# Attention scores from two float32r parts, two heads at a time on the row halves of TensorE's array

**Profiler page.** How to read it: one execution, slowest core, us unless ns; L and a number is a source line. 1 busy time by engine, 2 the same in 40 slices (tenths; PEclk the granted TensorE clock), 3 DMA queues, 4 the chain that set the end, 5 groups by cost and what they waited for, 6 DMA issues and landing times.

```text
span 4141.0 us, 78186 instructions
## 1 busy us (share of the span) xinstructions
PE 3957.9 (96%) x25984; PEld 2144.0 (52%) x25984; DVE 1871.2 (45%) x5500; ACT 2512.1 (61%) x3297; POOL 494.8 (12%) x357
## 2 busy tenths in 40 slices
PE   5999999999999999999999999999999999999996
PEld 3455555555554555555555545555545555545543
DVE  3354444444444444445444444544444444444433
ACT  0666666665666665666656566656566655666672
POOL 1111011111011110111110111110111101111100
PEclk6999999999999999999999999999999999999996
DMA  3322323232323232322223232323232223232220
GB/s 81 63 65 59 63 58 67 56 70 54 68 51 74 56 70 54 69 50 68 62 55 63 54 70 56 73 52 67 52 73 56 67 57 67 52 72 58 50 44 13
DMA packets 153753, 249.45 MB, mean 60 GB/s; under 512 B 24891, under 2 KB 127593, under 8 KB 153205
## 3 DMA queue, kind: packets, MB, share of 16 engines
q1 hardware_dynamic: 153204, 242.51, 27.9%
HBM read 163.01 MB, written 80.65 MB: 59 GB/s over the span
## 4 chain that ended last, share of the span: by engine, by line
PE 94%; issue 2%; ACT 2%; DVE 1%; SPq 0%; DMA 0%; POOL 0%; POOLq 0%; DVEq 0%; ACTq 0%
PE ps_o L500 27%; PE ps_s L484 27%; PE ps_a L380 8%; PE ps_a L399 7%; PE ps_c L425 4%; PE ps_a L383 4%; PE ps_a L413 3%; PE ps_c L438 2%; PE ps_c L471 2%; PE ps_c L458 2%; PE ps_c L432 2%; PE ps_a L392 1%; ACT probs L574 1%; PE ps_c L448 1%; PE ps_c L442 1%
## 5 line engine op out<-in xcount | busy, mean ns | idle before, releaser
L574 ACT ACTIVATE probs<-ps_s 115x808 f32<-115x808 f32 (+1 forms) x2688 | 2202.2, 842 | 1303.8 <-PE ps_s L484 1300.6
L484 PE MATMUL ps_s<-Qs,Ks 98*115 98x404 bf16 (+1 forms) x5376 | 1400.9, 356 | 93.5 <-issue 74.3
L500 PE MATMUL ps_o<-probs,v 115*17 115x404 f32 (+1 forms) x10752 | 1231.2, 528 | 0.9 <-ACT probs L574 0.9
L484 PEld LDWEIGHTS ps_s<-Qs,Ks 98*115 98x115 bf16 (+1 forms) x5376 | 606.5, 135 | 900.6 <-issue 551.5
L500 PEld LDWEIGHTS ps_o<-probs,v 115*17 115x17 f32 (+1 forms) x10752 | 181.4, 96 | 433.2 <-issue 413.2
L380 PE MATMUL ps_a<-w_conv_sb,xa_sb 128*108 128x192 f32 (+1 forms) x1792 | 360.4, 347 | 26.8 <-DVE h L697 18.4
L380 PEld LDWEIGHTS ps_a<-w_conv_sb,xa_sb 128*108 128x108 f32 (+1 forms) x1792 | 305.0, 181 | 104.0 <-DVE h L697 62.3
L399 PE MATMUL ps_a<-xnT,w_qk_sb 96*128 96x404 f32 x768 | 314.0, 532 | 4.5 <-ACT f L591 3.5
L1035 POOL TENSOR_TENSOR parts<-r,const 128x808 bf16<-128x808 f32 x96 | 168.6, 1756 | 1180.2 <-DVE r L715 1180.2
L711 DVE CAST parts<-f 128x404 bf16<-128x404 f32 x192 | 99.6, 519 | 428.8 <-ACT f L591 428.8
L1024 POOL TENSOR_TENSOR ve<-mv,const 117x7 f32<-117x7 f32 x32 | 6.7, 208 | 2104.2 <-DVE mv L767 2104.2
(11 more groups left out here) (119 smaller groups left out, 3405.4 us busy)
## 6 DMA issues: line engine op xcount, KB each, us to landing
scr_parts<-parts SPq DMA_DIRECT2D x96, 606.0 KB, 3.0
Qs<-scr_parts SPq DMA_DIRECT2D x576, 101.0 KB, 3.8
Ks<-scr_parts SPq DMA_DIRECT2D x576, 101.0 KB, 4.9
xa_sb<-in_x SPq DMA_DIRECT2D x32, 756.0 KB, 4.8
out<-y SPq DMA_DIRECT2D x32, 486.0 KB
xb_sb<-in_x SPq DMA_DIRECT2D x64, 189.0 KB, 5.1
out<-y SPq DMA_DIRECT2D x32, 60.8 KB
scr_shift<-in_no_shift SPq DMA_DIRECT2D x32, 37.9 KB, 2.2
```

The costliest lines, as they stand in the source:

```text
L484: last = mm(ps_s[0:rows(tile), n % 2, hf, 0:HF], Ks[:, (half + g) % 2, j, TS * tile:TS * tile + rows(tile)], Qs[:, (half + g) % 2, j, hf * ...
L500: last = mm(ps_o[32 * j:32 * j + HD + 1, hf, 0:HF], v[0:m, half, tile, 4 * g + j], probs[0:m, (half + unit) % 2, j, hf * HF:hf * HF + HF], ...
L574: nc.scalar.activation(probs[0:m, (half + unit) % 2, j].rearrange("p (a n) -> p a n", a=2), ps_s[0:m, n % 2, :, 0:HF], ACT.Exp).then_inc(s ...
```

**Starting point.**

- time, median of 3 runs: 4133.57 us (4121.15 to 4134.81)
- span of the profiled execution: 4141.0 us
- TensorE matmuls busy: 3957.9 us, 96%
- TensorE weight loads busy: 2144.0 us, 52%
- ScalarE busy: 2512.1 us, 61%
- VectorE busy: 1871.2 us, 45%
- GpSimd busy: 494.8 us, 12%
- mean granted TensorE clock: 0.948 of full speed

**Reference program.**

```python
h = tok(x)                                    # 16x16 patches, stride 8: 729 tokens + cls, 192 channels
h = concatenate([h, txt], axis=1)             # + 77 text tokens: N = 807
h = h + attention(layernorm(h))               # 12 heads of 16 channels
h = h + soft_moe(layernorm(h))                # 8 experts x 4 slots

# attention
q, k, v = split(x @ qkv_w.T + qkv_b)
attn = softmax(einsum('bhnd,bhmd->bhnm', q, k) * hd ** -0.5)
out = einsum('bhnm,bhmd->bhnd', attn, v)
return out @ proj_w.T + proj_b
```

**Patch.** Q and K are split into two float32r parts (a rounded one and the rest, both by VectorE) and loaded as 48 rows, three products of parts, and two shift rows. Two neighbouring heads lie on rows 0 to 49 and 64 to 113. A quarter computes one half of the queries for two heads, one matmul on each row half of the array, each into its own bank. ScalarE's exponential keeps its size and writes one half of the columns of two heads; the matmuls with V may start after two quarters of a unit instead of four. GpSimd's part of the split is gone.

```diff
-KB = 6
+KB = 3
 KR = KB * HD
 KS = KR + 2
...
-Q_PARTS = (0, 0, 1, 1, 0, 2)
-K_PARTS = (0, 1, 0, 1, 2, 0)
+ROWS = 64
+Q_PARTS = (0, 1, 0)
+K_PARTS = (0, 0, 1)
...
-        parts = sb("parts", [128, 2, 3, NP], BF16)
-
-        Qs = sb("Qs", [KS, 2, 4, NP], BF16)
-        Ks = sb("Ks", [KS, 2, 4, NP], BF16)
+        parts = sb("parts", [128, 2, 2, NP], F32R)
+
+        Qs = sb("Qs", [128, 2, 2, NP], F32R)
+        Ks = sb("Ks", [128, 2, 2, NP], F32R)
...
                 for first, dst, which in ((0, Qs, Q_PARTS), (D, Ks, K_PARTS)):
-                    src = scr_parts[first:first + D].rearrange("(h d) s n -> d h s n", d=HD)
-                    for b, part in enumerate(which):
-                        sp.dma_start(dst[HD * b:HD * b + HD, half], src[:, 4 * g:4 * g + 4, part])\
-                            .then_inc(sem[signal], 16)
+                    src = scr_parts[first:first + D].rearrange("(g p r d) s n -> d g p r s n", p=2, r=2, d=HD)
+                    for r in range(2):
+                        for b, part in enumerate(which):
+                            sp.dma_start(dst[ROWS * r + HD * b:ROWS * r + HD * b + HD, half].bitcast(F32), src[:, g, :, r, part])\
+                                .then_inc(sem[signal], 16)
...
-                for hf in range(2):
-                    last = mm(ps_s[0:rows(tile), n % 2, hf, 0:HF],
-                              Ks[:, (half + g) % 2, j, TS * tile:TS * tile + rows(tile)],
-                              Qs[:, (half + g) % 2, j, hf * HF:hf * HF + HF], start=True, stop=True)
+                hf, p = divmod(j, 2)
+                for r in range(2):
+                    last = mm(ps_s[0:rows(tile), n % 2, r, 0:HF],
+                              Ks[ROWS * r:ROWS * r + KS, (half + g) % 2, p, TS * tile:TS * tile + rows(tile)],
+                              Qs[ROWS * r:ROWS * r + KS, (half + g) % 2, p, hf * HF:hf * HF + HF],
+                              start=True, stop=True)
                 last.then_inc(sem["s_filled"], 1)
...
-                if hf == 0:
-                    pe.wait_ge(sem["exp_done"], upto("exp_done", b, 4 * unit + 4))
-                    if unit == 0:
-                        pe.wait_ge(sem["a_drained"], upto("a_drained", b, a_nth["v", 3]))
+                pe.wait_ge(sem["exp_done"], upto("exp_done", b, 4 * unit + 2 * hf + 2))
+                if hf == 0 and unit == 0:
+                    pe.wait_ge(sem["a_drained"], upto("a_drained", b, a_nth["v", 3]))
...
-                nc.scalar.activation(probs[0:m, (half + unit) % 2, j].rearrange("p (a n) -> p a n", a=2),
+                hf, p = divmod(j, 2)
+                nc.scalar.activation(probs[0:m, (half + unit) % 2, 2 * p:2 * p + 2, hf * HF:hf * HF + HF],
                                      ps_s[0:m, n % 2, :, 0:HF], ACT.Exp).then_inc(sem["exp_done"], 1)
...
-                    V.tensor_tensor(r[:, buf, cols], f[:, buf, cols], parts[:, buf, 0, cols], ALU.subtract)\
-                        .then_inc(sem["r_ready"], 1)
+                    V.tensor_tensor(parts[:, buf, 1, cols], f[:, buf, cols], parts[:, buf, 0, cols], ALU.subtract)\
+                        .then_inc(sem["lo_ready"], 1)
...
-            def split(a, c, half):
-
-                pool.wait_ge(sem["r_ready"], upto("r_ready", a, 2 * c + 2))
-                buf = (half + c) % 2
-                G_.tensor_tensor(parts[:, buf, 1], r[:, buf], const[:, 6, 0:1].to_broadcast([128, NP]), ALU.add)\
-                    .then_inc(sem["mid_ready"], 1)
-                pool.wait_ge(sem["mid_ready"], upto("mid_ready", a, c + 1))
-                G_.tensor_tensor(parts[:, buf, 2], r[:, buf], parts[:, buf, 1], ALU.subtract)\
-                    .then_inc(sem["parts_ready"], 1)
```

More of the change, by code:

```diff
@@ L28 @@
 F32 = mybir.dt.float32
-BF16 = mybir.dt.bfloat16
+F32R = mybir.dt.float32r
 C, IMG, P, S, D = 3, 224, 16, 8, 192
@@ L67 @@
     flag_seen=3, ln1_pool=2, xn_ready=1,
-    hi_ready=6, r_ready=6, mid_ready=3, parts_ready=3, parts_written_0=16, parts_written_1=16, parts_written_2=16,
+    hi_ready=6, lo_ready=6, parts_written_0=16, parts_written_1=16, parts_written_2=16,
     group_loaded_0=192, group_loaded_1=192, group_loaded_2=192, m_loaded=384, shift_written=16,
-    shift_loaded_0=16, shift_loaded_1=16, shift_loaded_2=16, s_filled=84, exp_done=84, pv_done=42,
+    shift_loaded_0=32, shift_loaded_1=32, shift_loaded_2=32, s_filled=84, exp_done=84, pv_done=42,
     o_copied=6, o_bcast=6, o_guess=6, o_chain=7, o_ready=3,
@@ L134, in early_fusion @@
         f = sb("f", [128, 2, NP])
-        r = sb("r", [128, 2, NP])
-        parts = sb("parts", [128, 2, 3, NP], BF16)
-        Qs = sb("Qs", [KS, 2, 4, NP], BF16)
-        Ks = sb("Ks", [KS, 2, 4, NP], BF16)
+        parts = sb("parts", [128, 2, 2, NP], F32R)
+        Qs = sb("Qs", [128, 2, 2, NP], F32R)
+        Ks = sb("Ks", [128, 2, 2, NP], F32R)
         v = sb("v", [TL, 2, NT, NH, HD + 1])
@@ L148, in early_fusion @@
         neg = sb("neg", [NH, NP])
-        shift = sb("shift", [NH, 2, NP], BF16)
+        shift = sb("shift", [NH, 2, NP], F32R)
+        no_shift = sb("no_shift", [NH, 2, NP])
         probs = sb("probs", [TL, 2, 4, NP])
@@ L266, in write_parts @@
                         sp.wait_ge(sem["group_loaded_2"], upto("group_loaded_2", a, 0))
-                    sp.wait_ge(sem["parts_ready"], upto("parts_ready", a, c + 1))
-                    sp.dma_start(scr_parts[128 * c:128 * c + 128], parts[:, (half + c) % 2])\
+                    sp.wait_ge(sem["lo_ready"], upto("lo_ready", a, 2 * c + 2))
+                    sp.dma_start(scr_parts[128 * c:128 * c + 128], parts[:, (half + c) % 2].bitcast(F32))\
                         .then_inc(sem[f"parts_written_{c}"], 16)
@@ L273, in load_group @@
                 for first, dst, which in ((0, Qs, Q_PARTS), (D, Ks, K_PARTS)):
-                    src = scr_parts[first:first + D].rearrange("(h d) s n -> d h s n", d=HD)
-                    for b, part in enumerate(which):
-                        sp.dma_start(dst[HD * b:HD * b + HD, half], src[:, 4 * g:4 * g + 4, part])\
-                            .then_inc(sem[signal], 16)
+                    src = scr_parts[first:first + D].rearrange("(g p r d) s n -> d g p r s n", p=2, r=2, d=HD)
[3 more added lines that the diff above has]
+                                .then_inc(sem[signal], 16)
             def load_shift(g, half):
-                sp.dma_start(Qs[KR:KS, half], scr_shift[:, 4 * g:4 * g + 4])\
-                    .then_inc(sem[f"shift_loaded_{g}"], 16)
+                src = scr_shift.rearrange("s (g p r) n -> s g p r n", p=2, r=2)
+                for r in range(2):
+                    sp.dma_start(Qs[ROWS * r + KR:ROWS * r + KS, half].bitcast(F32), src[:, g, :, r])\
+                        .then_inc(sem[f"shift_loaded_{g}"], 16)
             def load_for_maxima(a, half):
@@ L295, in send_shift @@
                 sp.wait_ge(sem["shift_ready"], upto("shift_ready", a, 1))
-                sp.dma_start(scr_shift.rearrange("s h n -> h s n"), shift[:]).then_inc(sem["shift_written"], 16)
+                sp.dma_start(scr_shift.rearrange("s h n -> h s n"), shift[:].bitcast(F32)).then_inc(sem["shift_written"], 16)
                 sp.wait_ge(sem["shift_written"], upto("shift_written", a, 16))
@@ L347, in step @@
                         sp.sem_inc(sem["m_loaded"], PER["m_loaded"])
-                        sp.dma_start(scr_shift, t["no_shift"]).then_inc(sem["shift_written"], 16)
-                        sp.dma_start(Qs[KR:KS, 1 - parity], t["no_shift"][:, 0:4]).then_inc(sem["shift_loaded_0"], 16)
+                        sp.dma_start(scr_shift.rearrange("s h n -> h s n"), no_shift[:])\
+                            .then_inc(sem["shift_written"], 16)
+                        for r in range(2):
+                            sp.dma_start(Qs[ROWS * r + KR:ROWS * r + KS, 1 - parity].bitcast(F32), no_shift[0:2])\
+                                .then_inc(sem["shift_loaded_0"], 16)
                 if fin:
@@ L481, in scores @@
                     pe.wait_ge(sem[f"group_loaded_{g}"], upto(f"group_loaded_{g}", b, 192))
-                    pe.wait_ge(sem[f"shift_loaded_{g}"], upto(f"shift_loaded_{g}", b, 16))
-                for hf in range(2):
-                    last = mm(ps_s[0:rows(tile), n % 2, hf, 0:HF],
-                              Ks[:, (half + g) % 2, j, TS * tile:TS * tile + rows(tile)],
-                              Qs[:, (half + g) % 2, j, hf * HF:hf * HF + HF], start=True, stop=True)
+                    pe.wait_ge(sem[f"shift_loaded_{g}"], upto(f"shift_loaded_{g}", b, 32))
+                hf, p = divmod(j, 2)
+                for r in range(2):
+                    last = mm(ps_s[0:rows(tile), n % 2, r, 0:HF],
+                              Ks[ROWS * r:ROWS * r + KS, (half + g) % 2, p, TS * tile:TS * tile + rows(tile)],
+                              Qs[ROWS * r:ROWS * r + KS, (half + g) % 2, p, hf * HF:hf * HF + HF],
+                              start=True, stop=True)
```

(23 more changed lines are left out.)

**Outcome.** Slower: a run takes 14.7% more time than it did.

The changed kernel took 4734.78 us (4698.75 to 4760.99, 4 runs) against 4134.19 us: ratio 1.1466, 95% interval 1.1385 to 1.1546. It is 15% slower; 3920 us had been forecast, "faster". Runs of one kernel can differ by a few per cent, the longer ones at a lower granted clock, so ratios compare only the runs within 1.5% of a kernel's fastest.

A forecast was written before the change was run, and what follows sets the result against it. The prediction took TensorE, 94% of the chain of waits, to bound the kernel. Saving 457 us of scores, less 237 us for layout changes and 20 us for waits, gave net 200 us and 3920 us, 8 times in 10 between 3700 and 4200.

The forecast's parts named there:

- TensorE bounds the kernel, so what shortens the scores shortens the run.: Whole run: TensorE is 94% of the chain of waits, the score matmuls 27%, so shorter scores mean a shorter run.
- way to the other side: Score pair: float32r at half pace or halves not overlapping, still 0.42 us, layout changes pure loss, 4370 us; slower 0.20.
- A step loses 0.17 us, 457 us in all.: Score steps: the two matmuls stream together on separate row halves, saving about 0.17 us in each of 2688 steps, 457 us.
- float32r keeps bf16's pace: Score matmuls: a condition of the 457 us saving, that float32r streams as fast as bf16; no row showed float32r.
- Layout changes give back 237 us.: Work between scores: about 74 more array layout changes per image, 32 images, 0.1 us each, cost 237 us.
- 20 us of waits for ScalarE, and nothing from GpSimd.: Between scores: 20 us allowed for waits on exponentials; GpSimd's splitting (168.6 + 165.3 us) goes but isn't in the chain.
- The loads into Q and K: Loads into Q and K: they keep their bytes; no time was put on them.
- The range.: Whole kernel: 3920 us, 8 times in 10 between 3700 and 4200 us.
- The net of the full-clock terms: Whole kernel: the 457 us saved, less 237 us for layout changes and 20 us for waits, stated as net 200 us.

**Why the prediction was wrong.**

The prediction was 3920 us, faster; the kernel took 4734.78 us, against 4134.19 us before.

**The main cause: each score matmul works on 50 rows of TensorE's array (on one half of its rows, with a second head's on the other half) where it worked on 98, and TensorE's granted clock fell from 0.948 to 0.801.** The lower of its two levels (1.2 and 2.4 GHz) held for 40% of the profiled span instead of 10%. At the full clock the change is neither gain nor loss: 67 of an image's 84 quarters (a quarter is one score step with the work behind it) took 96.17 us after it and 96.54 us before.

That the rows move the clock is shown by two comparisons in which only the rows differ. With 14 rows of zeros times ones added to each of the two 50-row matmuls, which changes neither the result nor the time at the full clock (96.20 us), the clock rose to 0.861 in the profiled run and 0.874 to 0.881 in the others, and the time fell to 4419.18 us. With the two matmuls one after the other on the whole array in float32r, 66 rows gave a clock of 0.758 and 5163.31 us, 114 rows 0.954 and 4247.46 us, at the same pace where the clock was full. On 50 rows, also one after the other, it was 0.606 and 6563.31 us. Less streaming alone explains little: the kernel before with one of its two score matmuls left out, on 98 rows, had a clock of 0.934 and took 3834.86 us. Nor is it float32r alone: 50 rows in bf16, one after the other, gave 0.708 and 5641.3 us.

Step by step:

- *"TensorE bounds the kernel, so what shortens the scores shortens the run."* The first half held: TensorE is 90% of the chain after the change. The second half is the step that failed. It took the clock for given; no term of the sum and no way to the other side had a clock that falls. The matmuls of probabilities and V rose from a mean of 528 to 615 ns, and at a fall of the clock four Q and K matmuls went from 1.62 to 3.06 us, with nothing changed in either.
- *A step loses 0.17 us, 457 us in all.* At the full clock it lost 5.0 us in 67 quarters, 0.07 us a step; scaled to 84 quarters and 32 images that is an estimated 200 us. The pair does stream together: in bf16 its step takes 0.30 us, one matmul alone 0.27, and the 67 quarters take 92.98 us in pairs and 103.25 us with the same matmuls one after the other on one row half.
- *float32r keeps bf16's pace*, a condition that the sum put at nothing. With bf16 parts the pair's 67 quarters take 92.98 us instead of 96.17: float32r costs 3.2 us, about 128 us in all by the same scaling, and eats most of the 3.6 us (143 us) that the pair alone gains on the kernel before. A score matmul's median weight load is 173 ns in float32r against 125 ns in bf16; that the loads are the reason is argued, not shown.
- *Layout changes give back 237 us.* Right in kind: the pieces around the scores grew by 4.6 us in 67 quarters against the kernel before, which scales to 185 us, and by 8.8 us, 353 us scaled, against the float32r kernel on 114 rows of the whole array. They grew as much in bf16, with or without pairs, so it comes with the row halves. The Trainium skill, page "TensorEngine Tiling (Array Packing)", section "Key Properties", says that switching the tiling mode drains TensorE; the trace fits that, with 1.49 us for eight V matmuls between two pairs (2057.06 to 2058.55 us) against 1.31 us between two score steps before (2051.85 to 2053.16).
- *20 us of waits for ScalarE, and nothing from GpSimd.* The waits don't show: with the clock full, TensorE was not busy for 0.4 us of the 67 quarters, and for 0.2 us before. GpSimd's 335 us came off without a trace in the time. The loads into Q and K never ended a wait from 1000 to 3000 us.
- *The range.* The net of the full-clock terms was 200 us by forecast, which makes 3933 us and not the 3920 that was stated, and is 200 - 185 = 15 us by measurement. That alone would have given about 4120 us: inside the range of 3700 to 4200, but by its width, with hardly any of the gain. The way to the other side that it named, 4370 us for a pair that gains nothing, isn't what happened either: the pair gained, and the fall of the clock cost about 4735 - 4120 = 615 us.

What the clock answers to is not fully settled. The padding to 64 rows brought back 316 of these 615 us, and no run has more rows in a pair. Rows at work at one time don't tell everything apart: one bf16 matmul on 98 rows kept 0.934, two at once on 50 rows each 0.890, at nearly the same streaming time. So the use of the row halves may count too. And at equal rows bf16 keeps a higher clock than float32r (0.890 against 0.801 in pairs, 0.708 against 0.606 one after the other); whether the type counts or only its longer steps is open. Repeating the float32r pair in 34 of 84 quarters left the clock at 0.775 to 0.811, so more of the same 50-row streams is no cure.

The Trainium skill, page "TensorE: Matmul & The Clock Gate", section "What's actually happening", says that the gate follows how busy the engine has been. The trace differs, if busy means the time in which matmuls run: 50.00 of 50.00 us were busy at 0.50.

**What to carry to other kernels.**

A matmul over few rows takes as long as one over many (the shortest float32r score matmul took 336 ns on 50 rows and 339 ns on 114), and here it also cost the clock of everything around it. Before cutting the contraction in a kernel that TensorE bounds, look at the granted clock by slices, and price the change once at each level; a stretch at the full clock, cut at the same two instructions in both traces, separates what the instructions cost from what the clock costs. Where rows are free, filling them with zeros times ones is worth a run.

**What the runs showed of the hardware that was not expected.**

- The granted clock went with the rows of the score matmuls: in float32r kernels that run them one after the other 0.606 on 50 rows of a row half, 0.758 on 66 and 0.954 on 114 rows of the whole array. Rows that hold zeros times ones count: 14 of them in each matmul of the pair raised the clock from 0.801 to 0.861 and above.
- The clock fell with TensorE busy and no gap in its timeline, behind a run of 32-row, 32-column matmuls and two 50-row pairs, and then stayed low for 34 and 50 us of dense work.
- A pair on the two row halves costs about as much as one matmul (0.30 against 0.27 us a step in bf16), but the pieces around it grow, by 4.6 us in 67 quarters (among them Q and K from 8.6 to 9.3 us, V from 3.9 to 4.5, patches from 12.0 to 12.8).
- float32r costs little at the full clock: 3.2 us in 67 quarters in pairs (96.17 against 92.98 us), 2.7 us one after the other (99.25 us on 114 rows, against 96.54 us in bf16 on 98).
